# Attention blocks opened by four one-row matmuls from a kept broadcast of minus the maximum, in place of a full broadcast matmul per block

## The diff under test

Step `D` builds `diag` in one buffer instead of four. A new step `MINUS`, once for each query tile and pass, multiplies ones by `diag` into a bank of the ring, and ScalarE copies the result to `minus_max` in SBUF, which has four slots; every partition then holds minus the maximum of all 512 queries. A new step `ADD` stands at the head of each group of four blocks. It takes the banks of all four blocks at once and opens each with a matmul of one row (row 0, 32, 64 or 96 of `ones_r` and of `minus_max`), where before each block had its own matmul with all 128 rows. The four banks of a group have neighbouring places in the ring. The plan moves with this: scores are computed one query tile further ahead, at most `i + 3` of the other steps stand behind the block `i` of a group, and `Y` comes a group earlier for the first tiles. ScalarE writes the raw output of a tile straight into `attnT`, and the multiplication by the reciprocals works in place.

```diff
--- before
+++ after
@@ -32,10 +32,10 @@
 ROT_SLOTS = 2
-DIAG_SLOTS = 4
+MINUS_SLOTS = 4
 GROUP = 4
 AHEAD = 6
-S_AHEAD = 3
+S_AHEAD = 4
 EARLY = 2
@@ -99,27 +99,35 @@
                 scores(u, 22 + u, 22.9 + u)
+                if u < S_AHEAD - 1:
+                    timed.append((24.1 + u, ("MINUS", u)))
             timed.sort(key=lambda x: x[0])
...
         else:
+            timed.append((1.5, ("MINUS", S_AHEAD - 1)))
             for t in range(AHEAD, tiles):
-                a = self.start[t] - t - 4
+                a = self.start[t] - t - 8
                 tile(t, max(a - 12, 0), max(a - 7.5, 2.5), max(a - 3.5, 5))
             for u in range(S_AHEAD, tiles):
-                a = self.start[u] - u - 4
+                a = self.start[u] - u - 8
                 scores(u, max(a, 0), max(a + u, 2.5))
+                timed.append((max(self.start[u] - 6.5, 5.5), ("MINUS", u)))
             for u in range(tiles):
...
                 if u < tiles - 1:
-                    timed.append((GROUP * (g + 3) + 1.5, ("Y", u)))
+                    timed.append((GROUP * (g + 3 if u >= 5 else g + 2) + 1.5, ("Y", u)))
             if which == "body":
...
                 for u in range(S_AHEAD):
-                    scores(u, *[(end - 7, end - 5), (end - 3.5, end - 1.5), (end + 5, end + 6)][u])
+                    if u < S_AHEAD - 1:
+                        scores(u, end - 9.5 + 2.2 * u, end - 8 + 2.2 * u)
+                        timed.append((end - 6.6 + 2.2 * u, ("MINUS", u)))
+                    else:
+                        scores(u, end + 5, end + 6)
             timed.sort(key=lambda x: x[0])
@@ -128,11 +136,17 @@
                 n = min(GROUP, end - GROUP * g)
+                done = 0
+                if n > 0:
+                    self.steps.append(("ADD", g))
                 for i in range(n):
...
                         self.steps.append(("ACC", GROUP * g + i - 2))
-                    self.steps += mine[len(mine) * i // n:len(mine) * (i + 1) // n]
+                    put = len(mine) * (i + 1) // n if i < n - 1 else len(mine)
+                    put = min(put, i + 3) if i < n - 1 else put
+                    self.steps += mine[done:put]
+                    done = max(done, put)
                 if n <= 0:
@@ -159,13 +173,24 @@
         self.tile_no = {t: i for i, t in enumerate(projected)}
-        self.ring = [s for s in self.steps if s[0] in ("PROJ", "S", "Q", "K", "ST", "SUM", "Y")]
+        self.ring = [s for s in self.steps if s[0] in ("PROJ", "S", "Q", "K", "ST", "SUM", "Y", "MINUS")]
         self.ready_no = {s: i + 1 for i, s in enumerate(self.ring)}
-        self.places = self.ring + [None] * (-len(self.ring) % RING)
+        self.places = []
+        for s in self.steps:
+            if s[0] == "ADD":
+                self.places += [("ST", GROUP * s[1] + i) for i in range(GROUP)]
+            elif s in self.ready_no and s[0] != "ST":
+                self.places.append(s)
+        assert len(self.places) == len(self.ring)
+        self.places += [None] * (-len(self.places) % RING)
+        for s in self.steps:
+            if s[0] == "MINUS" and self.blocks and s[1] != S_AHEAD - 1:
+                old = (s[1] - MINUS_SLOTS) % tiles
+                assert self.steps.index(s) > self.steps.index(("ADD", (self.start[old + 1] - 1) // GROUP))
         self.place = {s: i for i, s in enumerate(self.places) if s}
...
         for s in self.ring:
-            engine = "exp" if s[0] == "ST" else "act" if s[0] in ("PROJ", "Q", "K") else "dve"
+            engine = "exp" if s[0] == "ST" else "act" if s[0] in ("PROJ", "Q", "K", "MINUS") else "dve"
             count[engine] += 1
@@ -284,12 +309,12 @@
         xn_first = sb("xn_first", [P, GT, D], F32)
-        diag = sb("diag", [P, DIAG_SLOTS, G, P], F32R)
+        diag = sb("diag", [P, G, P], F32R)
+        minus_max = sb("minus_max", [P, MINUS_SLOTS, G * P], F32R)
         rope_a = sb("rope_a", [P, RC], F32)
...
         stage = sb("stage", [P, STAGE_SLOTS, G + 2, P], F32R)
-        attnT = sb("attnT", [P, 2, PAIRS * P], F32)
         recipT = sb("recipT", [P, PAIRS * P], F32)
@@ -297,9 +322,9 @@
         chunk_max = sb("chunk_max", [P, 2, G, 4], F32)
-        attn_raw = sb("attn_raw", [P, 2, PAIRS * P], F32)
+        attnT = sb("attnT", [P, 2, PAIRS * P], F32)
         recip8 = sb("recip8", [P, 8], F32)
-        neg_max = sb("neg_max", [P, DIAG_SLOTS, G], F32)
+        neg_max = sb("neg_max", [P, G], F32)
         ident_r = sb("ident_r", [P, P], F32R)
@@ -607,8 +632,11 @@
                         act.wait_ge(pv_done, count("block", plan.start[u + 1]))
-                        act.wait_ge(attn_ready, count("unit", u - 1))
-                        nc.scalar.copy(attn_raw[:, u % 2, :], attn_bank[u % 2][:, 0:PAIRS * P]).then_inc(attn_raw_ready, 1)
+                        act.wait_ge(ring_ready, count("ring", plan.ready_no["Y", u - 2] if u >= 2 else 0))
+                        nc.scalar.copy(attnT[:, u % 2, :], attn_bank[u % 2][:, 0:PAIRS * P]).then_inc(attn_raw_ready, 1)
+                    elif s[0] == "MINUS":
+                        act.wait_ge(ring_ready, count("ring", plan.ready_no[s]))
+                        nc.scalar.copy(minus_max[:, s[1] % MINUS_SLOTS, :], ring_bank[plan.bank(s)][:, :]).then_inc(ring_emptied["act"], 1)
                     elif s[0] == "LNT":
@@ -771,15 +799,16 @@
                         u = s[1]
-                        slot, n = u % DIAG_SLOTS, plan.chunks(u)
+                        n = plan.chunks(u)
                         dve.wait_ge(ring_emptied["dve"], count("dve", plan.emptied["S", u, G - 1, n - 1][1]))
-                        nc.vector.tensor_reduce(neg_max[:, slot, :], chunk_max[:, u % 2, :, 0:n], AX_X, ALU.max,
+                        dve.wait_ge(diag_ready, count("diag", plan.diag_no[u]))
+                        nc.vector.tensor_reduce(neg_max[:, :], chunk_max[:, u % 2, :, 0:n], AX_X, ALU.max,
                                                 negate=True).then_inc(neg_done, 1)
                         dve.wait_ge(neg_done, count("diag", plan.diag_no[u] + 1))
-                        old = plan.start[(u - DIAG_SLOTS) % TILES + 1] - 1
-                        dve.wait_ge(ring_ready, count("ring", plan.ready_no["ST", old] if plan.blocks and u != S_AHEAD else 0))
-                        nc.vector.tensor_tensor(diag[:, slot, :, :], ident.unsqueeze(1).broadcast_to([P, G, P]),
-                                                neg_max[:, slot, :].unsqueeze(2).broadcast_to([P, G, P]), ALU.mult).then_inc(diag_ready, 1)
+                        before = ("MINUS", (u - 1) % TILES)
+                        dve.wait_ge(ring_ready, count("ring", plan.ready_no[before] if plan.blocks or u > 0 else 0))
+                        nc.vector.tensor_tensor(diag[:, :, :], ident.unsqueeze(1).broadcast_to([P, G, P]),
+                                                neg_max[:, :].unsqueeze(2).broadcast_to([P, G, P]), ALU.mult).then_inc(diag_ready, 1)
                     elif s[0] == "SUM":
@@ -793,8 +822,7 @@
                         dve.wait_ge(attn_raw_ready, count("unit", u + 1))
-                        dve.wait_ge(ring_ready, count("ring", plan.ready_no["Y", u - 2] if u >= 2 else 0))
-                        nc.vector.tensor_tensor(attnT[:, u % 2, :], attn_raw[:, u % 2, :], recipT[:, :],
+                        nc.vector.tensor_tensor(attnT[:, u % 2, :], attnT[:, u % 2, :], recipT[:, :],
                                                 ALU.mult).then_inc(attn_ready, 1)
@@ -963,14 +991,29 @@
                         last.then_inc(ring_ready, 1)
+                    elif s[0] == "MINUS":
+                        u = s[1]
+                        pe.wait_ge(diag_ready, count("diag", 0 if plan.blocks and u == S_AHEAD - 1 else plan.diag_no[u] + 1))
+                        nc.tensor.matmul(take_ring_bank(s)[:, :], ones_r[:, :], diag[:, :, :], start=True, stop=True).then_inc(ring_ready, 1)
+                    elif s[0] == "ADD":
+
+                        these = [("ST", GROUP * s[1] + r) for r in range(GROUP)]
+                        for u in [plan.blocks[i][0] for _, i in these if plan.blocks[i][1] == 0]:
+                            if u >= S_AHEAD - 1:
+                                pe.wait_ge(ring_emptied["act"], count("act", plan.emptied["MINUS", u][1]))
+                            else:
+                                for before in (plan_first, plan_body):
+                                    pe.wait_ge(ring_emptied["act"], count("act", before.emptied["MINUS", u][1] - before.n_emptied["act"]))
+                        opened = [take_ring_bank(st) for st in these]
+                        for r, st in enumerate(these):
+                            row = slice(32 * r, 32 * r + 1)
+                            nc.tensor.matmul(opened[r][:, :], ones_r[row, :], minus_max[row, plan.blocks[st[1]][0] % MINUS_SLOTS, :],
+                                             start=True, stop=False)
                     elif s[0] == "ST":
...
```

(5 more changed lines are left out.)

## What the kernel has to compute

```python
    q = (hidden_states @ Wq).reshape(b, s, H, D).transpose(0, 2, 1, 3)      # 16 heads
    k = (hidden_states @ Wk).reshape(b, s, HKV, D).transpose(0, 2, 1, 3)    # 4 heads
    v = (hidden_states @ Wv).reshape(b, s, HKV, D).transpose(0, 2, 1, 3)
    q = _apply_rope(q, cos, sin)
    k = _apply_rope(k, cos, sin)
    qg = q.reshape(b, HKV, G, s, D)
    scores = jnp.einsum('bkgqd,bkpd->bkgqp', qg, k) * scale
    scores = jnp.where(causal, scores, jnp.float32(-1e+30))
    probs = jax.nn.softmax(scores, axis=-1)
    out = jnp.einsum('bkgqp,bkpd->bkgqd', probs, v).reshape(b, H, s, D)
    return out.transpose(0, 2, 1, 3).reshape(b, s, H * D) @ Wo
```

## Baseline

| | before |
|---|---|
| time, median of 3 (lowest to highest) | 2537.53 us (2536.8 to 2537.96) |
| the profiled execution: its own time | 2539.77 us |
| its span | 2537.9 us |
| TensorE busy | 2385.4 us, 94% |
| TensorE weight loads | 1696.7 us, 67%, x13092 |
| GpSimd busy | 1695.4 us, 67% |
| VectorE busy | 1484.9 us, 59% |
| ScalarE busy | 1040.4 us, 41% |
| the exponential (ScalarE, line 622) | x1088, mean 599 ns |
| values by probabilities (TensorE, line 990) | x4352, mean 385 ns, busy 529.2 us |
| chain that ended last | TensorE 72%, issue 14%, GpSimd 7%, VectorE 5% |

### Profiler output for the unedited kernel

The page is one execution under the profiler, slowest core; times in us unless marked ns, Lnnn a source line. Parts: engine busy times, 40 slices in busy tenths (PEclk is TensorE's granted clock), DMA queues, the critical chain, the costliest instruction groups (busy, mean ns, idle before and its releaser), DMA issues.

```text
span 2537.9 us, 50244 instructions
## 1 busy us (share of the span) xinstructions
PE 2385.4 (94%) x12980; PEld 1696.7 (67%) x13092; DVE 1484.9 (59%) x3418; ACT 1040.4 (41%) x2131; POOL 1695.4 (67%) x1619
## 2 busy tenths in 40 slices
PE   7889998999899999999987999989998999999998
PEld 6667665766566666666866666657665766666667
DVE  5576645665466646664555665456645666466544
ACT  4334443443434444443433444434343444434433
POOL 5547785677667776776434577847785777667763
PEclk9999998999899999999999999989998999999989
DMA  4000000000000000000100000000000000000001
GB/s 129 0 1 2 1 1 2 1 1 2 2 1 2 1 1 1 1 1 1 50 18 1 1 1 2 1 2 1 1 1 2 2 1 1 1 1 1 1 1 33
DMA packets 11670, 17.86 MB, mean 7 GB/s; under 512 B 496, under 2 KB 10224, under 8 KB 11376
## 3 DMA queue, kind: packets, MB, share of 16 engines
q1 hardware_dynamic: 8448, 8.39, 1.0%
q0 software_dynamic: 1088, 3.67, 0.6%
q10 hardware_dynamic: 1840, 2.36, 0.3%
HBM read 10.22 MB, written 4.19 MB: 6 GB/s over the span
## 4 chain that ended last, share of the span: by engine, by line
PE 72%; issue 14%; POOL 7%; DVE 5%; DVEq 1%; ACT 0%; POOLq 0%; ACTq 0%
PE bank L990 18%; PE bank L975 17%; PE bank L973 11%; PE bank L963 9%; PE bank L938 6%; PE bank L1010 5%; POOL split L465 4%; PE bank L1002 2%; PE bank L949 2%; DVE attnT L797 2%; POOL work L508 1%; DVE recipT L788 1%; DVE recipT L792 1%; PE bank L876 0%; DVE bank L769 0%
## 5 line engine op out<-in xcount | busy, mean ns | idle before, releaser
L508 POOL TENSOR_TENSOR work<-work 128x512 f32<-128x512 f32 x960 | 1257.0, 1312 | 142.8 <-PE bank L1002 55.0
L622 ACT ACTIVATE work<-bank 128x512 f32<-128x512 f32 x1088 | 650.1, 599 | 854.2 <-PE bank L975 408.2
L975 PE MATMUL bank<-split 128*128 128x512 f32 x2176 | 684.4, 396 | 0.0
L766 DVE TENSOR_REDUCE chunk_max<-bank 128x1 f32<-128x512 f32 (+1 forms) x768 | 479.2, 641 | 257.7 <-PE bank L963 253.7
L990 PE MATMUL bank<-work,values 128*64 128x256 f32 x4352 | 529.2, 385 | 0.3 <-ACT work L622 0.3
L973 PE MATMUL bank<-diag,ones_r 128*128 128x512 f32 x1088 | 492.6, 453 | 37.0 <-ACT values L582 12.5
L963 PE MATMUL bank<-split 128*128 128x512 f32 (+2 forms) x1280 | 456.6, 402 | 4.8 <-DVE chunk_max L769 4.6
L975 PEld LDWEIGHTS bank<-split 128*128 128x128 f32 x2176 | 412.6, 190 | 70.2
L990 PEld LDWEIGHTS bank<-work,values 128*64 128x64 f32 x4352 | 287.9, 136 | 198.5 <-issue 54.1
L484 POOL TENSOR_TENSOR rotated<-rope_a,rope_b 128x320 f32<-128x320 f32 x128 | 111.5, 871 | 368.2 <-DVE rope_b L756 367.9
L769 DVE CUSTOM_DVE_ANT_0 bank<-bank,causal 128x384 f32<-128x384 f32 (+3 forms) x512 | 283.6, 563 | 119.3 <-PE bank L963 111.0
(11 more groups left out here) (77 smaller groups left out, 2163.7 us busy)
## 6 DMA issues: line engine op xcount, KB each, us to landing
res<-in_L_attn_hidden_states SPq DMA_DIRECT2D x8, 512.0 KB, 3.7
out<-res SPq DMA_DIRECT2D x8, 512.0 KB, 2.9
wqkv<-in_L_attn_Wq POOLq DMA_DIRECT2D x2, 512.0 KB, 8.8
wout<-in_L_attn_Wo POOLq DMA_DIRECT2D x4, 256.0 KB, 11.1
work<-in_L_ffn_w_gate ACTq DMA_DIRECT2D x1, 768.0 KB, 4.9
work<-in_L_ffn_w_up ACTq DMA_DIRECT2D x1, 768.0 KB, 7.9
work<-in_L_ffn_w_down ACTq DMA_DIRECT2D x1, 768.0 KB, 11.8
cos_t<-rope_cos POOLq DMA_DIRECT2D x1, 512.0 KB, 13.8
```

The costliest lines, as they stand in the source:

```text
L508: nc.gpsimd.tensor_tensor(row_acc[:, u % 2, :], probsT[:, i % P_SLOTS, :], other, ALU.add).then_inc(added, 1)
L622: nc.scalar.activation(probsT[:, i % P_SLOTS, :], ring_bank[plan.bank(s)][:, :], ACT.Exp).then_inc(exp_done, 1)
L766: nc.vector.tensor_reduce(cell, src, AX_X, ALU.max).then_inc(ring_emptied["dve"], 1)
L975: last = nc.tensor.matmul(sb_, keys[:, part, j * P:(j + 1) * P], queries[:, :, u * P:(u + 1) * P], start=False, stop=(part == 1 and j < u))
```

## A guess before measuring

The prediction took TensorE's busy time to bound the attention passes. Savings of 188 us less 30 for broadcasts, 30 for shape changes and 20 for weight loads and banks gave 108 us, hence 2430 us, range 2385 to 2500.

## Timing with the edit

| | before | after |
|---|---|---|
| time, median of 5 (lowest to highest) | 2537.96 us (2536.8 to 2540.62) | 3019.49 us (3012.36 to 3033.6) |
| ratio, 95% interval | | 1.19 (1.1873 to 1.1926) |
| the profiled execution's span | 2537.9 us | 3031.8 us |
| TensorE busy | 2385.4 us | 2569.9 us |
| TensorE idle (span less busy) | 152.5 us | 461.9 us |

The changed kernel is 19% slower, 481 us. First the page of the kernel after: the span, the busy times, the granted clock in 40 slices, and the groups that answer to the broadcast of the earlier trace rows and to the scores behind it.

What follows compares the result with a forecast made beforehand.

Steps and rivals of the forecast that it cites:

- TensorE bounds the attention, so its busy time is what to save: Attention passes: TensorE sets the time, busy 99.07 of 100 us between 1000 and 1100 us, at a granted clock of 1.00.
- Four banks at once and the extra weight loads cost 20 us: Group opening: four weight loads for one and four of six banks cost 0.05 to 0.1 us a group, taken as 20.
- Four one-row matmuls run side by side: Head of each group: the four opening matmuls overlap, so a group of four saves three times 0.23 us.
- The sign that the prediction took for it: Products with the values: sixteen half-width matmuls take 1.78 us, 0.11 us each, while one is listed at 385 ns.
- A group saves three times 0.23 us, 188 us in all, less 30 us for changes of shape: Block openings: 272 groups save 188 us; a second change of tile shape per group, at 0.11 us, costs 30 us.
- The 128 new broadcasts cost 30 us: One new broadcast per query tile and pass, 128 in all at 0.23 us, costs 30 us.
- The copies on ScalarE stay off the path: Copies of the broadcast to SBUF fall on ScalarE, 41% busy, and add no time.
- The way to a slower kernel is that the one-row matmuls do not run side by side, 2617 us: Group opening: one-row matmuls run one after another at 0.23 us, saving nothing, 2537.5 + 80 us; chance of slower 0.12.
- the rivals named: Group opening: one-row matmuls one after another, about 2617 us; in between, partly hidden weight loads; chance of slower 0.12.

## Review

### Why the prediction was wrong

The prediction was 2430 us, 108 us less than before, in a range of 2385 to 2500.

**The main cause.** The changed kernel took 3019 us in place of 2538 because taking four of the six PSUM banks at once left the steps between the blocks with banks whose block had only just been issued. TensorE then waited for ScalarE's exponential, 281 us in all, and its granted clock fell from 0.972 to 0.915. With the same matmuls and the same four banks, and only the other steps moved so that a bank is handed on later, the kernel took 2579 us: 440 of the 481 us go with this lag. The order of the banks alone shows it too: with full-height opening matmuls and one order of steps, four banks at once took 3139 us and banks in turn 2582 us.

**How the lag divides.** Between the profiled executions of the kernel as changed and of the one with the steps moved, 451 us apart, TensorE's idle time goes from 461.9 to 191.1 us, 271 us, and its busy time for the same work from 2569.9 to 2389.4 us, 180 us. (The first of the two traces lacks the records of 112 mask matmuls; in the second all 128 of them are worth 5 us of busy time.) The idle part is the waits for the exponential, 281 us in the one and 15 us in the other. Of the busy part most is the clock: at mean clocks of 0.915 and 0.966, with levels of 2.4 and 1.2 GHz, the time at the lower level is 2 x 0.085 x 3032 = 515 us and 2 x 0.034 x 2581 = 175 us. By the records of the two traces TensorE was busy for 426 and for 131 us of this, and 295 us more of work at half speed is 148 us. The other 33 us of the 180 are not explained by the clock. So of 451 us, 271 are idle time and 148 the clock.

That the idle time is what lowered the clock is read from the order of events (behind a stretch of 8 us with 3 us idle came 5 us of unbroken work at a clock of 0.61) and was not tested by itself. It can't be the whole rule: with banks in turn and one-row matmuls TensorE was idle for only 131 us, less than before the change, and its clock was 0.958; with 304 us idle, in the run that allows one step fewer behind a block, it was 0.962.

**Point by point.**

- *TensorE bounds the attention, so its busy time is what to save.* True of the kernel before. But the step from there to the sum assumed that its queue would stay full, and that rested on slack that the change spent. In passes of 136 blocks read from the traces, no bank of a block was asked for less than 1.29 us after the block's last matmul before the change. After it 54 to 58 requests a pass came within 0.84 us, the wait that recurs in the timeline where a step stands directly behind its block, and by the plan 24 stood there. With the steps moved it was one request a pass.
- *Four banks at once and the extra weight loads cost 20 us.* This is the step that failed. It weighed what it costs to have four banks free when the group opens, and that is little: the idle time ahead of the opening matmuls was 47.9 us after and 37.0 us before. It did not ask who gets the banks next: measured, 440 us in place of 20. The Trainium skill, "TensorEngine Tiling (Array Packing)", section "Gotcha 1: PSUM Pressure", says that row tiling raises the pressure on PSUM because different row tiles write to different banks. The trace agrees that the banks became scarce, with 281 us of waits for banks that were still being read; but the kernel with full-height matmuls to four banks at once has 278 us of them, so that they come from taking four banks and not from the height of the matmuls.
- *Four one-row matmuls run side by side.* True: four took 0.44 us to the start of what follows, and a single one 0.42 us. The sign that the prediction took for it was none, though: half-width products of 256 columns follow each other at 0.11 us and full-height matmuls of 512 columns at 0.23 us, the same time for a column, so those products run one after another, and a listed 0.39 us only shows that records of neighbours overlap. That this step held is luck as far as its argument goes. The Trainium skill, "TensorE: Matmul & The Clock Gate", section "Measured speedup vs the span model", gives a speedup of 3.07 for four row tiles of 32 rows at 512 columns. For one-row matmuls these traces show more: four single ones among full-height neighbours would take 4 x 0.42 = 1.68 us, 3.8 times the 0.44 us (an estimate from the two rows).
- *A group saves three times 0.23 us, 188 us in all, less 30 us for changes of shape.* Mis-sized. It let four one-row matmuls take as long as one of full height, 0.23 us. They took 0.44 us. The change of shape was about right: the pair behind them took 0.57 us in place of 0.47, 27 us in 272 groups. The four full-height matmuls that they replace took 0.34 us and three times 0.23 us, so a group saves 1.03 - 0.44 - 0.10 = 0.49 us, some 133 us in all (an estimate from these rows). With the four banks held in both cases, one-row against full height was worth 119 us, not 158. With the banks in turn, where nothing runs side by side, one-row matmuls cost 371 us, 0.34 us each. There 0.19 us of each is the matmul itself (0.42 against 0.23 us) and 0.10 us the pair behind it; a part of the rest is the clock, 0.958 against 0.977.
- *The 128 new broadcasts cost 30 us.* About right: with banks in turn and full-height matmuls, the kernel took 43 us more than before, and that holds the waits for the broadcasts and the new order of steps too.
- *The copies on ScalarE stay off the path.* True as far as the runs show. The kernel with full-height matmuls in turn makes all 128 of them and is only those 43 us slower.
- *The way to a slower kernel is that the one-row matmuls do not run side by side, 2617 us.* The kernel did get slower, but not in this way: they do run side by side, and the waits that cost the time were not among the rivals named.

**What stays open.** With the lag gone, the change is still 41 us slower than the kernel before (ratio 1.016, 1.0143 to 1.0177). Against the kernel with banks in turn and full height, which takes the same time within 3 us, TensorE is busy for 37 us less (2389.4 against 2426.3) and idle for 38 us more (191.1 against 152.8). The rows account for the idle time: TensorE stood for 52.7 us ahead of the opening matmuls in place of 25.3, as four banks have to be empty together and VectorE was still reading one, and it waited for the exponential for 15 us in place of 1.4. Of the busy time it is known that the products with the values, now interrupted once in each group, are busy for 580.0 us in place of 536.7, and that the clock is 0.966 in place of 0.977; how what is left of the side-by-side opening divides among these was not measured. Also open are what lowered the clock with banks in turn and one-row matmuls, and what a ring of more banks would do.

### What to carry to other kernels

When a change takes several buffers of a ring at once, ask of every later step whose buffer it inherits and how long after that one was issued, and compare this with the time the reader needs: here 0.84 us from block to free bank, and a plan that handed banks on at zero. Waits on TensorE can be paid a second time: here 271 us of idle time came with 180 us more of busy time for the same work, of which 148 us are a lower clock. And price a small matmul by the distance from its start to the next one among the neighbours it will have, not by its size.

### What the runs showed of the hardware

- A one-row matmul of 512 columns between full-height ones took 0.42 us to the next start, where a full-height one took 0.23 us. Its weight load began with it, after 0.24 us in which the loader was idle, and so did that of the full-height matmul behind it (with banks in turn, over 1088 blocks, the loader was idle for 316 us ahead of the one-row loads and for 274 us ahead of the loads behind them, with no wait that the profile shows). Between full-height matmuls the load begins with the matmul ahead. The Trainium skill, "TensorE: Matmul & The Clock Gate", section "The mechanism", says that a weight load is pulled ahead of running matmuls if its row group does not conflict or if it goes to the background weight buffer. The trace agrees for loads between full-height matmuls, and for the four one-row tiles of a group; between the two heights, in the stretches shown, no load was pulled ahead.
- Four one-row matmuls in four row groups, to four banks, took 0.44 us together, hardly more than one.
- Interrupting the half-width products with full-width steps had a price as well. Their group was busy for 532.8 us where nothing interrupts them (at most `i + 2` steps behind a block, clock 0.962), for 580.0 us with one interruption in each of some 272 groups (0.966) and for 647.7 us with up to three (0.967); the last two kernels, 93 us apart, have the same matmuls and nearly the same waits for the exponential, 15 and 14 us.
- Half-width products of 256 columns followed each other at 0.11 us, full-height matmuls of 512 columns at 0.23 us: the same time for a column, and no sign that two half-width products ran side by side.
